# Attention loop of a transformer layer: the order of the attention-value, feed-forward, output-norm and transpose units changed

## The chip, the cores and the metric

The kernel runs on all eight cores of one Trainium2 chip, each core on its own two of the sixteen batch rows, without any exchange between cores. The metric is the device time of the slowest core, in microseconds (us). Times of single operations come from one profiled execution, read on its slowest core (core 6).

## What is computed

One layer, for x of 16 x 2048 x 1024 in float32: attention with 16 query heads and 2 key/value heads over a window of 256 positions, a residual with a layer norm, a complex-valued linear layer whose weights are unfolded from small factors, and again a residual with a layer norm.

```python
q = (x @ Wq + bq)...; k = (x @ Wk + bk)...; v = (x @ Wv + bv)...
scores = einsum('bgrsd,bgswd->bgrsw', qg, k_win)      # k_win: 256 neighbours
probs  = softmax(scores, axis=-1)
out    = einsum('bgrsw,bgswd->bgrsd', probs, v_win)
attn   = out @ Wo + bo
x  = layernorm(x + attn)
W_real = unfold(G1_R, G2_R); W_imag = unfold(G1_I, G2_I)   # 512 x 512
x_real, x_imag = split(x, 2, axis=-1)
ffn = concat([x_real @ W_real.T - x_imag @ W_imag.T + bias_real,
              x_real @ W_imag.T + x_imag @ W_real.T + bias_imag])
y  = layernorm(x + ffn)
```

## The kernel before

Each core takes its two batch rows b one after the other. A row of 2048 positions has 16 tiles of 128 positions. `emit_qkv(b, q)` projects four tiles at a time: it loads x, transposes it on PE (TensorE) and writes QT, KT and VB. Two such quarters are done ahead of the loop, the others behind iterations 5 and 9.

The loop over k = 0 to 17 is a software pipeline written out by hand. Iteration k works on three tiles at once: scores, exp and masks of tile S = k; attention-value products, their normalisation, the output projection and the first layer norm of tile P = k - 1; the feed-forward and the second layer norm of tile Q2 = k - 2. Every engine runs its own instructions strictly in the order in which the units are called, and waits on semaphores for the others; so the order of the calls is the schedule. No compiler changes it.

The units, with the engines that they use:

- `sc_unit(S, c, pair)` (L534): two score matmuls on PE for key block c (0 to 2) and head pair 0 or 1, into two PSUM banks that both pairs and all c share. `exp_unit` (L552): two exp passes on ACT (ScalarE), which free these banks. `mask_unit` (L568), for c = 0 and 2 only: two mask multiplications on POOL (GpSimd).
- `av_unit(P, quad)` (L591): twelve small matmuls for one quad of heads, into one of two PSUM banks (`quad % 2`). The bank must be free: its `normts_unit` of two quads earlier must have ended. The last matmul releases `recip_unit` (L609) and `normts_unit` (L619, four scalings), both on DVE (VectorE). In both kernels the order on DVE is recip 0, recip 1, norm 0, norm 1, and recip 2, recip 3, norm 2, norm 3.
- `attnT_unit(P)`: eight transposes of attn on PE (L641) into the bank pT, and a copy to attnT on DVE (L649). `wo_unit(P, half)` (L666 and the bias at L670): nine matmuls into the bank `pW[half]`; it waits for attnT and for the bank.
- `ln1_unit(P)`: two adds of the residual on DVE (L713), which free `pW[0]` and `pW[1]` and write pre1b; then `lnstats`: one pass over all of pre1b that sums the squares (L679) and four operations on one column (L682 to L689). `rstd1_unit`: Ln and Exp on ACT, three small operations on DVE.
- `x1t_unit(Q2)`: eight transposes of pre1b (L786), copy on DVE (L793). `statT_unit(Q2)`: two small transposes of the statistics (L762, L764), copy to srow on DVE (L770). `ffn_unit(Q2, half)` (L816, L820, L823): ten matmuls into `pW[half]`.
- `ln2out_unit(Q2)`: two adds out of `pW[half]` into pre2 on DVE (L838), which free the banks for wo; `lnstats` (L679 again, here with f32 input) and three more small operations; Ln and Exp on ACT (L865, L870); r2c (L877) and the output scaling (L884) on DVE; then the output DMA, issued from POOL's queue (L892), which waits for the scaling.

PE's order within a full iteration is: scores (0,0), x1t, av 0, scores (0,1), av 1, statT, ffn 0, scores (1,0), av 2, ffn 1, scores (1,1), av 3, attnT, scores (2,0), wo 0, scores (2,1), wo 1. DVE's order is: x1T copy, srow copy, recip and norm of quads 0 and 1, recip and norm of quads 2 and 3, attnT copy, ln2out, ln1, rstd1.

Of the kernel before, what the change touches and what calls it, by code (L numbers as in the profile page):

```python
# [18 lines left out]
def build_nc(debug=False):  # L19
# [139 lines left out]
    def ap3(base_ap, offset, dims):  # L159
        return AP(base_ap.tensor, offset, dims)  # L160

    def schedule(E):
# [439 lines left out]
        def recip_unit(b, S, quad):  # L602
            ring = S % 2
            i = None
            if cur == "v":
                E.wait(E.ev[f"av_{S % 2}_{quad}"])
                if quad == 0:
                    E.wait(E.res(f"attn{ring}")["f"])
                i = vec.reciprocal(Rrec[:, ring * 16 + quad * 4: ring * 16 + (quad + 1) * 4],  # L609
                                   ap3(pS[2 + quad % 2], 64, [[512, 128], [65, 4]]))  # L610
            E.inc("v", i)
# [285 lines left out]
        for b in range(NB):  # L897
            if b > 0:
                E.res("KTfree")["f"] = E.ev["lastAV"]["f"]
                E.res("VBfree")["f"] = E.ev["lastAV"]["f"]  # L900
            emit_qkv(b, 0)
            emit_qkv(b, 1)
            if b == 0:
                emit_wbuild()
            if debug and b == 0:
                if cur == "g":
                    gps.wait_ge(SEMH["s"], E.res("QT1")["r"][1])
                    gps.dma_start(dbg["dqt"], QT[:]).then_inc(SEMH["dc"], 16)
                E.c["dc"] += 16
            for k in range(18):  # L910
                S, P, Q2 = k, k - 1, k - 2
                if S < 16:
                    sc_unit(b, S, 0, 0)
                    exp_unit(b, S, 0, 0)
                if 0 <= Q2 < 16:
                    x1t_unit(b, Q2)
                if 0 <= P < 16:
                    av_unit(b, P, 0)
                if S < 16:
                    sc_unit(b, S, 0, 1)  # L920
                    exp_unit(b, S, 0, 1)
                    mask_unit(b, S, 0, 0)
                    mask_unit(b, S, 0, 1)
                if 0 <= P < 16:
                    av_unit(b, P, 1)
                if 0 <= Q2 < 16:
                    statT_unit(b, Q2)
                    ffn_unit(b, Q2, 0)
                if 0 <= P < 16:
                    recip_unit(b, P, 0)  # L930
                    recip_unit(b, P, 1)
                    normts_unit(b, P, 0)
                    normts_unit(b, P, 1)
                if S < 16:
                    sc_unit(b, S, 1, 0)
                    exp_unit(b, S, 1, 0)
                if 0 <= P < 16:
                    av_unit(b, P, 2)
                if 0 <= Q2 < 16:
                    ffn_unit(b, Q2, 1)  # L940
                if S < 16:
                    sc_unit(b, S, 1, 1)
                    exp_unit(b, S, 1, 1)
                if 0 <= P < 16:
                    av_unit(b, P, 3)
                    recip_unit(b, P, 2)
                    recip_unit(b, P, 3)
                    normts_unit(b, P, 2)
                    normts_unit(b, P, 3)
                    attnT_unit(b, P)  # L950
                if S < 16:
                    sc_unit(b, S, 2, 0)
                    exp_unit(b, S, 2, 0)
                    mask_unit(b, S, 2, 0)
                if 0 <= Q2 < 16:
                    ln2out_unit(b, Q2)
                if 0 <= P < 16:
                    wo_unit(b, P, 0)
                if S < 16:
                    sc_unit(b, S, 2, 1)  # L960
                    exp_unit(b, S, 2, 1)
                    mask_unit(b, S, 2, 1)
                if 0 <= P < 16:
                    wo_unit(b, P, 1)
                    ln1_unit(b, P)
                    rstd1_unit(b, P)
                if k == 5:
                    emit_qkv(b, 2)
                if k == 9:
                    emit_qkv(b, 3)  # L970
                if debug and b == 0 and k == 9:
                    if cur == "g":
                        gps.wait_ge(SEMH["s"], E.res("KT3")["r"][1])
                        gps.wait_ge(SEMH["v"], E.res("VB3")["r"][1])
                        gps.dma_start(dbg["dkt"], KT[:]).then_inc(SEMH["dc"], 16)
                        gps.dma_start(dbg["dvb"], VB[:]).then_inc(SEMH["dc"], 16)
                    E.c["dc"] += 32
            E.ev["lastAV"] = {"f": ("t", E.c["t"])}
# [88 lines left out]
```

## Time and profile before

| | us |
|---|---|
| median of two runs | 1486.08 |
| the two runs | 1473.71 and 1498.45 |
| the profiled execution, its own time | 1472.8 |
| its span on core 6 | 1471.2 |
| spans of the other cores | 1460.9 to 1466.3 |
| PE busy | 898.2 (61%) |
| DVE busy | 585.2 (40%) |
| ACT busy | 394.4 (27%) |
| POOL busy | 352.1 (24%) |

The span runs from the first to the last instruction of a core. All cores show a mean granted TensorE clock of 0.722 to 0.726 of the full 2.4 GHz. Matmuls are pipelined and their ends are modelled, so PE's busy time is not time at its peak. In the rows, "idle before" is the time that an engine did nothing ahead of an instruction, with what released it. About 265 us go by before the first attention tile is projected by wo; the two loops with the projections inside them make up the rest.

### The profile page before, as it was taken

The numbers are of one execution on the slowest core, as the hardware profiler recorded it, in microseconds if no ns is written. First come the engines' busy times: TensorE is split into PE (matmuls) and PEld (weight loads), VectorE is DVE, ScalarE is ACT, GpSimd is POOL, SyncE is SP. The second block draws the span as 40 slices with busy tenths as digits, with TensorE's granted clock in tenths as the row PEclk, the third lists the DMA queues.
The fourth block names the chain that finished last, engine by engine and source line by source line (L and its number), as shares of the span: only waits on it lengthen the run. The fifth ranks groups of instructions, "written<-read, shape, count | busy, mean of one in ns | idle before, by whom it ended". The sixth has DMA issues, their size and how long they took to land.

```text
span 1471.2 us, 17855 instructions; the slowest of 8 cores (1460.9 to 1471.2 us)
## 1 busy us (share of the span) xinstructions
PE 898.2 (61%) x4712; PEld 358.2 (24%) x4712; DVE 585.2 (40%) x1764; ACT 394.4 (27%) x675; POOL 352.1 (24%) x324
## 2 busy tenths in 40 slices
PE   0067235676587666676766476767477657675764
PEld 0032001222232223222222232222232223222221
DVE  0011442356414561544564111454415641456553
ACT  3332113322322223222220134222232232232210
POOL 0000003233312340332330103433213331233310
PEclk9997555667677777767676686767686768777766
DMA  5520000000100001000000200000200010000000
GB/s 140 175 69 1 0 1 0 1 15 30 72 1 15 15 30 57 16 15 15 15 30 15 100 29 1 15 15 16 72 1 15 29 65 8 15 16 29 16 15 29
DMA packets 15874, 44.57 MB, mean 30 GB/s; under 512 B 3091, under 2 KB 5539, under 8 KB 15782
## 3 DMA queue, kind: packets, MB, share of 16 engines
q0 software_dynamic: 9216, 33.56, 6.2%
q1 hardware_dynamic: 6566, 9.87, 2.4%
q8 instruction: 47, 0.77, 0.2%
q14 instruction: 45, 0.37, 0.1%
HBM read 26.65 MB, written 16.78 MB: 30 GB/s over the span
## 4 chain that ended last, share of the span: by engine, by line
PE 46%; DVE 24%; issue 11%; DMA 7%; ACT 7%; POOL 2%; DVEq 1%; SPq 0%; ACTq 0%; POOLq 0%
PE pW L816 12%; PE pW L440 9%; DVE scr L679 7%; PE pW L666 6%; DMA xs<-x 4%; PE pS L591 4%; DVE attn L619 4%; PE pS L534 4%; ACT EX L552 2%; DVE pre L838 2%; POOL EX L568 2%; PE pT L641 2%; DVE pre1b L713 2%; PE pW L820 2%; DMA xs<-wq 1%
## 5 line engine op out<-in xcount | busy, mean ns | idle before, releaser
L552 ACT ACTIVATE EX<-pS,expbias 128x512 bf16<-128x512 f32 x384 | 242.2, 681 | 361.2 <-PE pS L534 360.9
L568 POOL TENSOR_TENSOR EX<-EX,maskr_s 128x512 bf16<-128x512 bf16 x128 | 172.3, 1370 | 354.9 <-ACT EX L552 354.3
L568 POOL TENSOR_TENSOR EX<-EX,maskl_s 128x512 bf16<-128x512 bf16 x128 | 143.4, 1151 | 398.5 <-ACT EX L552 398.3
L666 PE MATMUL pW<-wo_sb,attnT 128*128 128x512 bf16 x512 | 175.3, 504 | 34.8 <-DVE pre L838 33.4
L534 PE MATMUL pS<-QT,KT 64*128 64x512 bf16 x384 | 118.6, 485 | 113.6 <-ACT EX L552 112.1
L440 PE MATMUL pW<-XT,wq_sb 128*128 128x512 bf16 x512 | 131.3, 424 | 9.2 <-DVE XT L420 9.2
L410 PE MATMUL pT<-identb,x_tm 128*128 128x128 bf16 x256 | 31.7, 302 | 156.7 <-ACT x_tm L400 142.5
L619 DVE TENSOR_SCALAR attn<-pS,Rrec 128x64 bf16<-128x64 f32 x512 | 110.0, 277 | 14.6 <-DVE Rrec L609 1.2
L609 DVE RECIPROCAL Rrec<-pS 128x4 f32<-128x4 f32 x128 | 20.0, 172 | 234.4 <-PE pS L591 233.4
L816 PE MATMUL pW<-wrt,x1T 128*128 128x512 bf16 x256 | 98.2, 526 | 17.4 <-DVE Rrec L609 14.8
L679 DVE SCALAR_TENSOR_TENSOR scr<-pre1b 128x1024 bf16<-128x1024 bf16 x32 | 92.6, 2893 | 3.3
L666 PEld LDWEIGHTS pW<-wo_sb,attnT 128*128 128x128 bf16 x512 | 55.6, 118 | 136.0 <-issue 114.4
L591 PE MATMUL pS<-VB,EX 128*128 128x65 bf16 x1536 | 82.3, 212 | 6.2 <-POOL EX L568 1.9
L499 DVE COPY VB<-pT 128x128 bf16<-128x128 bf16 x32 | 7.3, 228 | 194.4 <-PE pT L493 194.4
L641 PE MATMUL pT<-identb,attn 128*128 128x128 bf16 x256 | 30.8, 296 | 80.5 <-DVE attn L619 80.5
L591 PEld LDWEIGHTS pS<-VB,EX 128*128 128x128 bf16 x1536 | 66.8, 109 | 44.3 <-issue 44.0
L420 DVE COPY XT<-pT 128x1024 bf16<-128x1024 bf16 x32 | 22.1, 692 | 134.1 <-PE pT L410 134.1
L440 PEld LDWEIGHTS pW<-XT,wq_sb 128*128 128x128 bf16 x512 | 54.0, 107 | 84.7 <-issue 37.4
L449 ACT ACTIVATE QT<-pW,bq_sb 128x512 bf16<-128x512 f32 x64 | 44.0, 687 | 113.6 <-PE pW L440 113.6
L534 PEld LDWEIGHTS pS<-QT,KT 64*128 64x128 bf16 x384 | 24.1, 96 | 192.9 <-issue 191.6
L892 POOL DMA_DIRECT2D y<-outst x32 | 19.0, 595 | 197.6 <-DVE outst L884 194.1
L410 PEld LDWEIGHTS pT<-identb,x_tm 128*128 128x128 bf16 x256 | 24.2, 136 | 164.3 <-issue 164.3
(104 smaller groups left out, 929.9 us busy)
## 6 DMA issues: line engine op xcount, KB each, us to landing
xs<-x POOLq DMA_DIRECT2D x32, 512.0 KB, 4.5
y<-outst POOLq DMA_DIRECT2D x32, 512.0 KB, 3.0
wstage<-wq SPq DMA_DIRECT2D x4, 512.0 KB, 3.9
xs<-wq SPq DMA_DIRECT2D x4, 512.0 KB, 4.4
wstage<-wo SPq DMA_DIRECT2D x4, 512.0 KB, 4.2
xs<-wo SPq DMA_DIRECT2D x4, 512.0 KB, 4.4
wstage<-wk SPq DMA_DIRECT2D x1, 512.0 KB, 4.8
xs<-wv SPq DMA_DIRECT2D x1, 512.0 KB, 4.4
```

Of the source, the lines that this page charges most:

```text
L410: i = ten.transpose(pT[:, c * 128:(c + 1) * 128], x_tm[:, slot * D + c * 128: slot * D + (c + 1) * 128], identb[:]) if cur == "t" else None
L440: i = ten.matmul(pW[bank][:, :], wq_sb[:, c * 1024 + t * 128: c * 1024 + (t + 1) * 128], rhsXT(c), start=(c == 0), stop=(c == 7)) \
L449: i = sca.add(QT[:, parity * 4096 + t * 512: parity * 4096 + (t + 1) * 512], pW[bank][:, :], bq_sb[:, t:t + 1])
L534: i = ten.matmul(pS[quad % 2][:, :], lhsT, rhs, start=True, stop=True, tile_position=(rowbase, 0)) if cur == "t" else None
L552: i = sca.activation(EX[:, exi * 512:(exi + 1) * 512], pS[quad % 2][:, :], AF.Exp, bias=expbias[:])
L568: i = gps.tensor_mul(EX[:, exi * 512:(exi + 1) * 512], EX[:, exi * 512:(exi + 1) * 512], m[:]) \
L591: i = ten.matmul(pS[bank][:, hh * 65:(hh + 1) * 65], EX[:, exi * 512 + hh * 128: exi * 512 + (hh + 1) * 128], VB[:, (kb + 1) * 130 + g * 6 ...
L619: i = vec.tensor_scalar(attn[:, ring * 1024 + quadcol[quad] + hh * 64: ring * 1024 + quadcol[quad] + (hh + 1) * 64], ap3(pS[bank], hh * 65 ...
L641: i = ten.transpose(pT[:, c * 128:(c + 1) * 128], attn[:, ring * 1024 + c * 128: ring * 1024 + (c + 1) * 128], identb[:]) if cur == "t" el ...
L666: ten.matmul(pW[half][:, :], attnT[:, ring * 1024 + c * 128: ring * 1024 + (c + 1) * 128], wo_sb[:, c * 1024 + half * 512: c * 1024 + (hal ...
L679: lambda: vec.scalar_tensor_tensor(scr[:], pre_getter(), 1.0, pre_getter(), ALU.mult, ALU.mult, accum_out=stt[:, c0 + 2:c0 + 3]),
L816: ten.matmul(pW[half][:, :], x1T[:, ring * 1024 + c * 128: ring * 1024 + (c + 1) * 128], wsrc[:, wc * 512:(wc + 1) * 512], start=(c == 0), ...
```

## The change

Within the loop over k three things move; no unit is added, dropped or altered. `av_unit` of quad 1, with recip and norm of quads 0 and 1, and `av_unit` of quad 2 go behind ffn half 1 and the scores (1,1), directly ahead of `av_unit` of quad 3. `ln2out_unit` goes ahead of the scores, exp and masks (2,0). `attnT_unit` goes behind these, directly ahead of wo half 0.

```diff
-                if 0 <= P < 16:
-                    av_unit(b, P, 1)
                 if 0 <= Q2 < 16:
                     statT_unit(b, Q2)
                     ffn_unit(b, Q2, 0)
-                if 0 <= P < 16:
-                    recip_unit(b, P, 0)
-                    recip_unit(b, P, 1)
-                    normts_unit(b, P, 0)
-                    normts_unit(b, P, 1)
                 if S < 16:
                     sc_unit(b, S, 1, 0)
                     exp_unit(b, S, 1, 0)
-                if 0 <= P < 16:
-                    av_unit(b, P, 2)
                 if 0 <= Q2 < 16:
                     ffn_unit(b, Q2, 1)
                 if S < 16:
                     sc_unit(b, S, 1, 1)
                     exp_unit(b, S, 1, 1)
                 if 0 <= P < 16:
+                    av_unit(b, P, 1)
+                    recip_unit(b, P, 0)
+                    recip_unit(b, P, 1)
+                    normts_unit(b, P, 0)
+                    normts_unit(b, P, 1)
+                    av_unit(b, P, 2)
                     av_unit(b, P, 3)
                     recip_unit(b, P, 2)
                     recip_unit(b, P, 3)
                     normts_unit(b, P, 2)
                     normts_unit(b, P, 3)
-                    attnT_unit(b, P)
+                if 0 <= Q2 < 16:
+                    ln2out_unit(b, Q2)
                 if S < 16:
                     sc_unit(b, S, 2, 0)
                     exp_unit(b, S, 2, 0)
                     mask_unit(b, S, 2, 0)
-                if 0 <= Q2 < 16:
-                    ln2out_unit(b, Q2)
                 if 0 <= P < 16:
+                    attnT_unit(b, P)
                     wo_unit(b, P, 0)
```

PE's order becomes: scores (0,0), x1t, av 0, scores (0,1), statT, ffn 0, scores (1,0), ffn 1, scores (1,1), av 1, av 2, av 3, scores (2,0), attnT, wo 0, scores (2,1), wo 1. DVE's order becomes: x1T copy, srow copy, recip and norm of quads 0 and 1, recip and norm of quads 2 and 3, ln2out, attnT copy, ln1, rstd1.

## Rows read from the trace of the kernel before

**Rows 1.** The page's costliest groups: count, busy us, mean ns, idle before and releaser.
```profile
L666 PE MATMUL pW<-wo_sb,attnT 128*128 128x512 bf16 x512 | 175.3, 504 | 34.8 <-DVE pre L838 33.4
L679 DVE SCALAR_TENSOR_TENSOR scr<-pre1b 128x1024 bf16<-128x1024 bf16 x32 | 92.6, 2893 | 3.3
```

**Rows 2.** Stretches view: length, busy us (instructions) of each engine, PEclk, DMA share.
```profile
946.00:978.00 32.00, 22.09 (x116) 8.46 (x116) 16.81 (x54) 8.90 (x18) 10.59 (x9) 0.66 0.04 17
978.00:1007.00 29.00, 19.64 (x116) 7.57 (x116) 15.98 (x50) 8.07 (x16) 10.59 (x9) 0.74 0.05 19
```

**Rows 3.** Timeline, first half of an iteration: start us, length us, engine, line, [idle before].
```profile
959.87 1.16 PE L534 MATMUL pS<-QT,KT 64*128 64x512 bf16 x2 [4.36 <-ACT EX L552]
...
961.10 0.82 PE L591 MATMUL pS<-VB,EX 128*128 128x65 bf16 x12
...
961.85 0.27 PE L762 MATMUL pT<-identb,spair 128*1 128x128 bf16 x1
...
962.76 1.87 PE L816 MATMUL pW<-wrt,x1T 128*128 128x512 bf16 x4 [0.53 <-DVE Rrec L609]
...
967.23 0.61 PE L534 MATMUL pS<-QT,KT 64*128 64x512 bf16 x2
...
967.77 0.84 PE L591 MATMUL pS<-VB,EX 128*128 128x65 bf16 x12
...
968.42 1.90 PE L816 MATMUL pW<-wit,x1T 128*128 128x512 bf16 x4
```

**Rows 4.** Timeline, second half of the same iteration.
```profile
972.44 0.54 PE L591 MATMUL pS<-VB,EX 128*128 128x65 bf16 x12
...
973.09 0.18 DVE L609 RECIPROCAL Rrec<-pS 128x4 f32<-128x4 f32 x1 [4.19 <-PE pS L591]
973.38 1.82 DVE L619 TENSOR_SCALAR attn<-pS,Rrec 128x64 bf16<-128x64 f32 x8
...
976.65 0.69 DVE L649 COPY attnT<-pT 128x1024 bf16<-128x1024 bf16 x1 [1.44 <-PE pT L641]
...
977.26 0.68 DVE L838 SCALAR_TENSOR_TENSOR pre<-pW,pre1b 128x512 f32<-128x512 f32 x1
...
978.09 3.50 PE L666 MATMUL pW<-wo_sb,attnT 128*128 128x512 bf16 x8 [1.08 <-DVE pre L838]
...
984.00 0.39 PE L670 MATMUL pW<-bo_row,ones_row 1*128 1x512 bf16 x1
984.17 0.68 DVE L713 SCALAR_TENSOR_TENSOR pre1b<-pW,x_tm 128x512 bf16<-128x512 f32 x1
...
984.78 0.69 DVE L713 SCALAR_TENSOR_TENSOR pre1b<-pW,x_tm 128x512 bf16<-128x512 f32 x1
...
985.46 2.27 POOL L568 TENSOR_TENSOR EX<-EX,maskr_s 128x512 bf16<-128x512 bf16 x2
985.58 3.24 DVE L679 SCALAR_TENSOR_TENSOR scr<-pre1b 128x1024 bf16<-128x1024 bf16 x1
```

**Rows 5.** Timeline, four ffn matmuls at the higher granted clock.
```profile
999.30 1.02 PE L816 MATMUL pW<-wit,x1T 128*128 128x512 bf16 x4
```

**Rows 6.** Timeline, second batch: k = 1, without ln2out, and the start of k = 2.
```profile
917.87 0.69 DVE L649 COPY attnT<-pT 128x1024 bf16<-128x1024 bf16 x1 [1.45 <-PE pT L641]
...
918.91 3.57 PE L666 MATMUL pW<-wo_sb,attnT 128*128 128x512 bf16 x8 [0.67 <-DVE attnT L649]
...
924.51 2.27 POOL L568 TENSOR_TENSOR EX<-EX,maskr_s 128x512 bf16<-128x512 bf16 x2 [3.03 <-ACT EX L552]
...
926.65 1.23 DVE L679 SCALAR_TENSOR_TENSOR scr<-pre1b 128x1024 bf16<-128x1024 bf16 x1
...
930.68 1.16 PE L534 MATMUL pS<-QT,KT 64*128 64x512 bf16 x2 [2.70 <-ACT EX L552]
```

**Rows 7.** Timeline, ln2out in k = 16, its first add and what follows it on DVE.
```profile
1433.76 0.68 DVE L838 SCALAR_TENSOR_TENSOR pre<-pW,pre1b 128x512 f32<-128x512 f32 x1
...
1440.15 0.68 DVE L713 SCALAR_TENSOR_TENSOR pre1b<-pW,x_tm 128x512 bf16<-128x512 f32 x1
```

## Prediction

> **What bounds the kernel now.** I read the page's groups and the stretches view first, then the timeline of whole iterations of the attention loop, because no engine is full: in two adjacent iterations (946 to 978 and 978 to 1007 us) PE is busy 22.1 of 32 us and 19.6 of 29 us, DVE 16.8 and 16.0, POOL and ACT about 10 and 8 to 9, at a mean granted clock of 0.66 and 0.74 of full speed [rows 2]. So the period is a chain that hands over between engines, and the order of the units decides it. Followed in the timeline from one DVE statistics pass (L679) to the next, the chain is: the pass over pre1b and the small operations behind it, rstd1 on ACT, then the first exp pair that ACT holds behind rstd1, then the second score pair, for which PE has idled 4.36 us [rows 3]; from there PE is nearly solid: av1, the two transposes of statT, ffn half 0, scores, av2, ffn half 1, scores, av3 [rows 3, 4]. Behind av3 the last four-head groups are normalised on DVE (973.38 to 975.21), PE transposes attn, DVE copies attnT at 976.65, adds the first half of pre2 at 977.26, and wo half 0 starts on PE at 978.09 [rows 4]. While PE works through wo half 0, the scores and wo half 1 (to 984.39), DVE does the rest of ln2out: it runs from 977.26 to the first pre1b add at 984.17, 6.91 us [rows 4]. This is the overlap to look at: 6.91 us of DVE lies beside 6.3 us of PE. Over the kernel PE has waited for the pre2 add before wo only 33.4 us in 512 matmuls [rows 1].
>
> The last row of [rows 4] shows a second thing. The bf16 pass over pre1b takes 3.24 us, while POOL has masked since 985.46; where POOL was through by then it takes 1.23 us [rows 6]. Its mean over 32 is 2.893 us [rows 1]; four of the 32 (k = 1 and k = 16 of each batch) are short ones, so the other 28 have a mean of (92.6 - 4 x 1.23) / 28 = 3.13 us.
>
> **The change part by part.** No instruction is added or dropped; three things move, in 15 iterations per batch that have both P and Q2 (k = 2 to 16), and partly in k = 1.
>
> (a) *av1 goes behind ffn0, ffn1 and both scores of column 1, av2 behind it.* In front, PE gets to statT and ffn0 earlier by the av1 slot, 961.85 - 961.10 = 0.75 us, and to the scores after ffn1 earlier by the av2 slot, 968.42 - 967.77 = 0.65 us, together 1.40 us [rows 3]. Behind, av1, av2 and av3 now stand in a row, but only two PSUM banks hold them: av2 (bank of quad 0) must wait for the norm of quad 0, and that stands in DVE's order behind the reciprocal of quad 1, which waits for av1. Before, ffn0 lay over this norm. From rows 4: av start to its reciprocal 973.09 - 972.44 = 0.65; reciprocal to norm 0.29; four of the eight scalings that take 1.83 us, 0.92; hand-over from DVE to PE 0.26 (an estimate: norms end at 975.21, and 8 transposes of about 1.0 us plus their hand-over to the copy at 976.65 leave 0.2 to 0.4); av3 another 0.92 behind av2, when the norm of quad 1 is done; and from av3's start to the end of the last norm 975.21 - 972.44 = 2.77. Sum from av1's start: 0.65 + 0.29 + 0.92 + 0.26 + 0.92 + 2.77 = 5.81 us, where av3 alone took 2.77. So the last norm ends 5.81 - 2.77 - 1.40 = 1.64 us later. The bounds are 1.40 us earlier (no norm wait at all) and 4.4 us later (0.75 + 0.65 not won because something else holds the scores, the 3.04 us of waits whole, and a PE clock that falls in them, some 0.3 us per av). I take +1.6. Recip0 now waits on nothing but keeps its place; queued behind recip1 on DVE are only the norms and ln2out.
>
> (b) *ln2out goes ahead of attnT.* PE issues attn's transposes as before, and score pair (2,0) ahead of them, but DVE holds the attnT copy until ln2out has ended, and that includes the trip to ACT for rstd2. PE's next instruction, wo half 0, waits for that copy; nothing is left to put under the wait, since the score pair has gone ahead and everything else is behind wo in PE's order. Length of ln2out on DVE: 6.91 us with POOL masking beside it [rows 4], 6.39 us in the k = 16 iteration where POOL has nothing to mask (1433.76 to 1440.15) [rows 7]. ln2out also goes ahead of exp(2,0) on ACT and of the masks of (2,0) on POOL. On ACT its rstd2 pair now stands in front of exp(2,0), which so starts only near ln2out's end (before, exp(2,1) stood there in the same way). On POOL its output DMA, which waits for the output scaling, stands in front of the masks of (2,0), so these can't run beside ln2out's pass: I take the short 6.39. Who waits for these two delayed operations? Scores (2,1) need exp(2,0)'s banks, but come a wo half later; av of the next iteration needs the masks some 10 us later. Both are covered by wo; uncovered, the exp pair would cost its 1.27 us and the two masks 2.3. From the start of the copy to the first wo matmul, unhindered, 918.91 - 917.87 = 1.04 us [rows 6]. So last norm to wo half 0 becomes 6.39 + 1.04 = 7.43 us plus a gap of 0.05, where it was 978.09 - 975.21 = 2.88: +4.6 us. Bounds: +5.1 with the 6.91; below, the wait can't be under the 6.39 of one in-order engine, so +4.6 is the lower one too.
>
> (c) *What is given back.* First, the two pre1b adds. Now the second one waits for DVE: wo half 1 ends at 984.39, the add starts at 984.78 [rows 4], while about 0.2 us is the plain hand-over; with ln2out gone from there, 0.2 us come back (0 to 0.4). Second, the pass over pre1b. Before, POOL's queue held the masks of (2,1) until the output DMA of ln2out was issued, so they ran from 985.46 under the pass [rows 4]. Afterwards that DMA is issued as wo half 0 begins, the masks of (2,0) follow it (2.3 us), and those of (2,1) follow wo half 0 at the distance of the iteration that has no ln2out: 924.51 - 918.91 = 5.6 us behind its start, ended at 926.78, with the pass at 926.65 taking 1.23 us [rows 6]. So 3.13 - 1.23 = 1.9 us come back. Bounds 0 (the masks collide again) and 1.9. I take all of it, because the geometry is that of an iteration the trace has. What was hidden behind the pass is the third item: PE's idle of 4.36 us ahead of (0,1) shrinks to about 2.5.
>
> The Trainium skill (SBUF — State Buffer, the section on the shared port pair) says that a DVE operation with two SBUF inputs and a GpSimd operation that reads SBUF hold the port pair by turns, the later one blocked for the whole of the other. By that rule the pass is short once the masks start far enough ahead; 3.24 and 1.23 us agree with it, and it would give the same 1.9 us.
>
> Sum for a full iteration: 1.64 + 4.60 - 0.2 - 1.9 = 4.1 us, and I add 0.2 us for the slower clock in which av3 may stand after the new gaps (a value between 0 and 0.6): 4.3 us. There are 14 such iterations in a batch, k = 2 to 15: 28 x 4.3 = 120 us. k = 16 has no masks to be rid of: 1.6 + 4.6 = 6.2, twice, 12 us. k = 1 has only (a): 1.6, twice, 3 us. Sum +136 us. The profiled execution has a span of 1471.2 us and took 1472.8 us, which gives 1609, rounded to **1610 us**. The median of the two runs shown is 1486.08 us; the lower one, 1473.71, is the one that the profiled execution matches, so I forecast for such executions. Ahead of the loops (weights, projections) nothing changes.
>
> **The rivals.**
> 1. *The pass stays long.* If the masks of (2,1) still overlap the pass, 1.9 us are not given back: 4.3 + 1.9 = 6.2 us in 28 iterations, 174 + 15 = 189 us, 1662 us. For it: scores (2,1) stay between the halves of wo, so masks end within 0.2 us of the pass's start [rows 6], and a slow first half of wo half 1 or a slower exp moves this. Against: in that very geometry the pass was short.
> 2. *The granted clock stays up over ffn0.* Now PE comes to ffn half 0 after 4.36 us of idling, and its ten matmuls plus statT's release run 962.76 to 967.23, 4.47 us; its first four take 1.87 us, where four at the higher level take 1.02 [rows 3, 5], the clock at 1.2 and at 2.4 GHz. All ten would take 4.47 x 1.02 / 1.87 = 2.4 us. A shorter idle (2.5 us) and halves that follow each other closely could keep it up: 2.1 us back, plus 0.3 for the score pair. 4.3 - 2.4 = 1.9 us, 53 + 15 = 68 us, 1541 us. Against: behind an idle of only 2.70 us, at 930.68, the score pair took 1.16 us, as long as behind the 4.36 us [rows 3, 6].
> 3. *The other side, no slower: the clock stays up also over wo.* Wo half 0 takes about 4 us at the low level [rows 4] and about 2.1 at the high one; if both ffn0 and wo half 0 ran at 2.4 GHz, 4.3 - 2.4 - 1.9 = 0 us per iteration remained, and with 15 us of the edges 1488 us, 1.0% more. It decides only if 3.3 of the 4.3 us are given back, since 2% is 29.5 us, 1 us per iteration. Against: wo now stands behind the longest idle of all, about 6.2 us between the transposes and wo, and even behind 1 us of it the row shows the low level.
> 4. *The clock falls everywhere.* If the new 6.2 us idle also leaves wo half 1 at the low level, and the av waits do the same to part of ffn1, some 2.5 us come on top: 6.8 x 28 + 15 = 205, 1678 us.
>
> The Trainium skill (TensorE: Matmul & The Clock Gate, the table on why this matters for kernels) advises unbroken matmul bursts so that the array keeps its higher clock. It speaks for gathering the two ffn halves and thus for rival 2, and against the new wait ahead of wo; no row here shows the two halves together at the high level from their start.
>
> **How the numbers follow.** Likeliest, 1610 us, 0.68 (its own range 1580 to 1640). Rival 1 0.13, rival 2 0.09, rival 3 0.04, rival 4 0.06. The range 1575 to 1665 leaves out rivals 2, 3 and 4, 0.19. A measurement of this kernel can tell about 2% from no change. Slower by over 2%: all but rival 3, 0.95. Within 2%: 0.04. Faster 0.01: nothing in the sum reaches it, as both gathered edits shorten PE's order by 1.4 us only.
>
> **What would show it.** In the profile after: the attnT copy starts within 0.1 us of the end of the output scaling of ln2out (L884's operation) and not before it; wo half 0 has an idle of about 6 us before it whose releaser is that copy, over 170 us in total; av2 idles about 1.5 us behind av1 with the norm as releaser; the mean of the pass over pre1b falls from 2.89 to about 1.25 us; the loop's period is 33 to 36 us instead of 29 to 32; the chain of waits has a larger DVE share and a smaller PE share. The forecast is wrong if the copy gets in before ln2out, if the mean of the pass stays near 3 us (rival 1), or if the mean granted clock rises above 0.74 (rivals 2 and 3) or falls below 0.66 (rival 4).

## The result, and the profile after

The changed kernel takes 1660.03 us (median of 11 runs, 1643.15 to 1679.52), the kernel before, run beside it, 1472.77 us. The ratio is 1.126, with a 95% interval of 1.122 to 1.130: slower by 187 us, where 137 were forecast. It lies inside the stated range of 1575 to 1665. The ratio leaves out the runs in a slower state that some executions of any kernel fall into, four of the changed kernel's and two of the other's.

The page's groups of the changed kernel (count, busy us, mean ns, idle us before and releaser) answer to [rows 1]:

```profile
PE 933.9 (56%) x4712; PEld 367.5 (22%) x4712; DVE 521.5 (31%) x1764; ACT 394.0 (24%) x675; POOL 324.1 (20%) x324
L666 PE MATMUL pW<-wo_sb,attnT 128*128 128x512 bf16 x512 | 180.5, 516 | 183.0 <-DVE attnT L649 183.0
L591 PE MATMUL pS<-VB,EX 128*128 128x65 bf16 x1536 | 83.0, 213 | 75.1 <-DVE attn L619 62.9
```

PE's wait ahead of wo is now 183.0 us and its releaser the attnT copy; before it was 34.8 us behind the pre2 add. A wait of 62.9 us behind the normalisation, ahead of the av matmuls, is new; the page of the kernel before has 6.2 us of idle there:

```profile
L591 PE MATMUL pS<-VB,EX 128*128 128x65 bf16 x1536 | 82.3, 212 | 6.2 <-POOL EX L568 1.9
```

The view of one source line, L679, gives minimum, median and maximum of the pass over pre1b in ns:

```profile
L679 DVE SCALAR_TENSOR_TENSOR scr<-pre1b x32: 1224/1226/1481, 273.8 to 1626.7; 128x1024 bf16<-128x1024 bf16 x32
```

It was 2893 ns in the mean [rows 1]. The timeline of an iteration (core 5, start us, length us) shows where each stands; it answers to [rows 3, 4]:

```profile
1070.33 0.68 DVE L838 SCALAR_TENSOR_TENSOR pre<-pW,pre1b 128x512 f32<-128x512 f32 x1
1070.66 1.01 PE L641 MATMUL pT<-identb,attn 128*128 128x128 bf16 x8 [1.94 <-DVE attn L619]
...
1077.07 0.68 DVE L649 COPY attnT<-pT 128x1024 bf16<-128x1024 bf16 x1
1077.73 0.60 POOL L892 DMA_DIRECT2D y<-outst  x1 [20.79 <-DVE outst L884]
1078.00 3.57 PE L666 MATMUL pW<-wo_sb,attnT 128*128 128x512 bf16 x8 [6.33 <-DVE attnT L649]
1078.35 2.26 POOL L568 TENSOR_TENSOR EX<-EX,maskr_s 128x512 bf16<-128x512 bf16 x2
...
1083.63 2.27 POOL L568 TENSOR_TENSOR EX<-EX,maskr_s 128x512 bf16<-128x512 bf16 x2 [3.01 <-ACT EX L552]
...
1086.29 1.23 DVE L679 SCALAR_TENSOR_TENSOR scr<-pre1b 128x1024 bf16<-128x1024 bf16 x1
...
1090.04 0.37 PE L534 MATMUL pS<-QT,KT 64*128 64x512 bf16 x1 [2.39 <-ACT EX L552]
1090.61 0.58 PE L534 MATMUL pS<-QT,KT 64*128 64x512 bf16 x1 [0.20 <-ACT EX L552]
...
1092.03 1.87 PE L816 MATMUL pW<-wrt,x1T 128*128 128x512 bf16 x4 [0.53 <-DVE Rrec L609]
...
1097.04 1.89 PE L816 MATMUL pW<-wit,x1T 128*128 128x512 bf16 x4
...
1101.48 0.54 PE L591 MATMUL pS<-VB,EX 128*128 128x65 bf16 x12
...
1102.42 1.83 DVE L619 TENSOR_SCALAR attn<-pS,Rrec 128x64 bf16<-128x64 f32 x8
...
1103.96 0.70 PE L591 MATMUL pS<-VB,EX 128*128 128x65 bf16 x12 [1.94 <-DVE attn L619]
...
1104.96 0.82 PE L591 MATMUL pS<-VB,EX 128*128 128x65 bf16 x12 [0.31 <-DVE Rrec L609]
```

From ln2out's first add to the attnT copy are 6.74 us here, in which DVE runs ln2out, the trip to ACT included; in 25 of 30 iterations it is 6.38 or 6.39 us. Wo half 0 follows 0.93 us behind. The masks of (2,1) end before the pass over pre1b starts. Both ffn halves start at the lower clock in this iteration (1.87 and 1.89 us for four matmuls), as in the iteration of [rows 3]; what is new is how often that happens (below). The clock fell between the two scores (0,1), 0.37 and 0.58 us, behind 2.39 us of idle.

To compare whole kernels, I cut each period of the loop at the same six events in the timeline of the slowest core and took means, over the 26 of 31 periods that hold neither a projection nor the change of batch. "Pass" is the length of the pass over pre1b. The sections are: pass start to rstd1; rstd1 to the first ffn matmul; the ffn stretch (first matmul of half 0 to the end of half 1); end of ffn to the last norm; last norm to wo half 0; wo half 0 to the second pre1b add. The last 0.8 us, the add itself, are the same everywhere. The kernels with names that begin with x are the experiments of the next section.

```
                   pass | to rstd1 | to ffn |  ffn  | to norm | to wo | to add | period
before             2.97 |   4.49   |  3.83  |  7.73 |   3.02  |  2.85 |  6.82  |  29.54
after              1.24 |   2.75   |  3.01  |  8.21 |   6.78  |  7.29 |  6.88  |  35.72
x1_av_only         3.05 |   4.57   |  3.01  |  8.79 |   6.81  |  2.88 |  6.75  |  33.61
x2_ln2_only        1.23 |   2.74   |  3.83  |  7.85 |   3.02  |  7.29 |  6.78  |  32.32
x3_attnT_back      1.98 |   3.50   |  3.01  |  7.41 |   6.79  |  2.88 |  9.40  |  33.80
x4_norm0_first     1.24 |   2.75   |  3.01  |  7.99 |   5.64  |  7.30 |  6.67  |  34.18
x5_fill_wo         1.24 |   2.75   |  3.00  |  7.93 |   6.73  |  7.30 |  5.47  |  33.99
x8_fill_av0        1.24 |   2.75   |  2.93  |  6.49 |   6.71  |  7.68 |  6.68  |  34.05
x12_after_fills    1.24 |   2.76   |  2.73  |  5.33 |   6.68  |  7.61 |  4.84  |  30.76
x6_spdma           1.69 |   3.21   |  4.21  |  6.61 |   3.02  |  3.23 |  6.51  |  27.59
x7_before_fill     3.02 |   4.53   |  3.76  |  7.78 |   3.02  |  2.84 |  6.80  |  29.54
x9_before_fill16   2.92 |   4.44   |  3.48  |  5.69 |   3.02  |  2.79 |  6.81  |  27.02
x10_spdma_fill     1.54 |   3.06   |  3.63  |  5.68 |   3.02  |  2.83 |  6.98  |  25.99
x11_spdma_fill2    1.75 |   3.27   |  3.69  |  5.82 |   3.02  |  2.49 |  6.63  |  25.71
```

Before to after: -1.74 - 0.82 + 0.48 + 3.76 + 4.44 + 0.06 = +6.18 us. In 26 periods that is 161 us; the four periods with a projection grew by 3.7 to 6.4 us (18 together), the one over the change of batch by 6.2.

The cores of the changed kernel lie further apart than those of the kernel before (1461 to 1471 us), and in the order of their clocks. Two lines of the view of the cores:

```profile
core 3: 1621.6 us, clock 0.707
core 5: 1655.7 us, clock 0.690
```

On core 3 the same cut gives a period of 34.50 us with an ffn stretch of 7.28; on core 5, 35.72 and 8.21. Nearly all else is equal. The stretches view (length, busy us of the engines, clock, DMA) and the four-matmul groups show one iteration of core 5, then one of core 3:

```profile
1086.00:1123.40 37.40, 23.23 (x116) 8.57 (x116) 13.93 (x52) 8.36 (x16) 9.59 (x9) 0.63 0.04 15
1248.00:1282.00 34.00, 19.89 (x116) 7.84 (x116) 13.83 (x52) 8.39 (x16) 9.50 (x10) 0.70 0.04 16
1258.76 1.04 PE L816 MATMUL pW<-wit,x1T 128*128 128x512 bf16 x4
```

Most iterations settle near a period of 34.0 or one of 37.5 us and stay there for several in a row. Long ffn stretches, of 9.0 us or more, make 15 of the 26 on core 5 and 4 of the 26 on core 3; in the kernel before they make 8 of 26. In the short kind the clock is up again when ffn half 1 begins (1.04 us for four matmuls, against 1.89), and ffn takes 6.9 us instead of 9.2; the rest of the difference is in wo, 6.5 against 7.5. The time of the kernel is that of the core that spent most iterations in the long kind.

### The profile page after: what moved, and what is told of

Its sections match the earlier page's. It is cut to its first block, busy times and chain, and to the rows that moved or that the text cites. A ratio compares the mean times of both kernels' runs of the same rounds, so it can differ in the third digit from the quotient of the medians.

```text
span 1655.7 us, 17855 instructions; the slowest of 8 cores (1621.6 to 1655.7 us)
## 1 busy us (share of the span) xinstructions
PE 933.9 (56%) x4712; PEld 367.5 (22%) x4712; DVE 521.5 (31%) x1764; ACT 394.0 (24%) x675; POOL 324.1 (20%) x324
## 4 chain that ended last, share of the span: by engine, by line
PE 49%; DVE 23%; issue 12%; ACT 6%; DMA 6%; DVEq 1%; POOL 1%; SPq 0%; ACTq 0%; POOLq 0%
PE pW L816 12%; PE pW L666 10%; PE pW L440 8%; DVE attn L619 5%; PE pS L534 5%; DVE scr L679 5%; PE pS L591 4%; DMA xs<-x 3%; DVE pre L838 2%; ACT EX L552 2%; PE pW L820 2%; PE pW L670 1%; DVE attnT L649 1%; DVE Rrec L609 1%; DVE pre1b L713 1%
## 5 line engine op out<-in xcount | busy, mean ns | idle before, releaser
L666 PE MATMUL pW<-wo_sb,attnT 128*128 128x512 bf16 x512 | 180.5, 516 | 183.0 <-DVE attnT L649 183.0
L568 POOL TENSOR_TENSOR EX<-EX,maskr_s 128x512 bf16<-128x512 bf16 x128 | 144.7, 1153 | 111.5 <-ACT EX L552 110.9
L591 PE MATMUL pS<-VB,EX 128*128 128x65 bf16 x1536 | 83.0, 213 | 75.1 <-DVE attn L619 62.9
L816 PE MATMUL pW<-wrt,x1T 128*128 128x512 bf16 x256 | 107.2, 566 | 17.4 <-DVE Rrec L609 13.8
L713 DVE SCALAR_TENSOR_TENSOR pre1b<-pW,x_tm 128x512 bf16<-128x512 f32 x64 | 44.3, 692 | 207.1 <-PE pW L670 202.4
L865 ACT ACTIVATE st<-st 128x1 f32<-128x1 f32 x32 | 6.5, 203 | 343.1 <-DVE st L853 343.1
L816 PE MATMUL pW<-witn,x1T 128*128 128x512 bf16 x128 | 60.2, 624 | 0.0
```

The source lines that it names most:

```text
L568: i = gps.tensor_mul(EX[:, exi * 512:(exi + 1) * 512], EX[:, exi * 512:(exi + 1) * 512], m[:]) \
L591: i = ten.matmul(pS[bank][:, hh * 65:(hh + 1) * 65], EX[:, exi * 512 + hh * 128: exi * 512 + (hh + 1) * 128], VB[:, (kb + 1) * 130 + g * 6 ...
L666: ten.matmul(pW[half][:, :], attnT[:, ring * 1024 + c * 128: ring * 1024 + (c + 1) * 128], wo_sb[:, c * 1024 + half * 512: c * 1024 + (hal ...
L713: i = vec.scalar_tensor_tensor(pre1b[:, ring * 1024 + half * 512: ring * 1024 + (half + 1) * 512], pW[half][:, :], 1.0, x_tm[:, slot * D + ...
L816: ten.matmul(pW[half][:, :], x1T[:, ring * 1024 + c * 128: ring * 1024 + (c + 1) * 128], wsrc[:, wc * 512:(wc + 1) * 512], start=(c == 0), ...
```

## The experiments

My theory before the first runs: the loss is made of hand-over waits (DVE holds the attnT copy; av2 waits for its bank), and an additional clock loss over ffn comes from the long idle ahead of wo. Rivals: the gathering itself costs the clock; or one of the two edits is free.

**One edit alone.** `x1_av_only` is the kernel before with only the av units gathered:

```diff
... (the same calls are gone from their earlier places)
                 if 0 <= P < 16:
+                    av_unit(b, P, 1)
+                    recip_unit(b, P, 0); recip_unit(b, P, 1)
+                    normts_unit(b, P, 0); normts_unit(b, P, 1)
+                    av_unit(b, P, 2)
                     av_unit(b, P, 3)
```

> The kernel before with the av units gathered, and ln2out and attnT where they were. Theory 1 (each moved unit costs its own hand-over waits, the clock penalty of the ffn stretch comes from the long idle ahead of wo): scores to ffn 0.8 us shorter, ffn stretch 0.65 us shorter, last av group 3.7 us longer, pass over pre1b still 3 us: +2.3 us in 30 iterations, +68 us, ratio 1.045. Rival (the gathering itself brings the slower clock over the ffn halves): the ffn stretch is 0.5 us longer and not shorter, +3.4 us, ratio 1.07. Rival (gathering is free, because PE has all of its work earlier): ratio 1.00.

Measured: 1.086 (1.082 to 1.090). Of the table's sections, scores to ffn (-0.82) and the wait for the norms (+3.79) came as expected; the pass kept its 3 us. But the ffn stretch is 1.06 us longer where its order alone should make it 0.65 shorter: 1.7 us of clock, in a kernel that has no long idle ahead of wo, and whose idle ahead of scores (0,1) is as long as before (4.25 us in the mean). So my theory (1.045) is refuted and the rival (1.07) holds, with a still larger loss: the gathering itself loses the clock. Which part of it does, the waits behind ffn or the av matmuls that are missing between its halves, was not tried apart.

`x2_ln2_only` is the kernel before with ln2out ahead of scores (2,0) and attnT behind their masks:

```diff
-                    attnT_unit(b, P)
+                if 0 <= Q2 < 16:
+                    ln2out_unit(b, Q2)
                 if S < 16:
                     sc_unit(b, S, 2, 0); exp_unit(b, S, 2, 0); mask_unit(b, S, 2, 0)
-                if 0 <= Q2 < 16:
-                    ln2out_unit(b, Q2)
                 if 0 <= P < 16:
+                    attnT_unit(b, P)
                     wo_unit(b, P, 0)
```

> The kernel before with ln2out ahead of scores, exp and masks (2,0) and attnT behind them; the av units where they were. Theory 1: last norm to wo half 0 4.4 us longer (7.3 us), pass over pre1b 1.2 us instead of 3.0 and so 1.75 us back, and 1.1 us more of the ffn stretch at the lower clock: +3.8 us in 28 iterations, ratio 1.075. Rival (the clock penalty comes from the gathering): +2.7 us, ratio 1.055. Rival (the whole of the loss is this wait and the gathering costs nothing): ratio 1.12.

Measured: 1.050 (1.045 to 1.054). Last norm to wo is 7.29 us (+4.44), the pass 1.23 us, and the ffn stretch 7.85, near the 7.73 of before. So this edit costs +2.78 us per period and next to no clock over ffn: the rival's +2.7 and not my theory's +3.8. The two ratios add to 1.136, the changed kernel has 1.126: the parts are nearly additive.

**Undoing one wait in the changed kernel.** `x3_attnT_back` puts attnT ahead of ln2out again, and leaves ln2out ahead of scores, exp and masks (2,0):

```diff
                     normts_unit(b, P, 3)
+                    attnT_unit(b, P)
                 if 0 <= Q2 < 16:
                     ln2out_unit(b, Q2)
...
-                    attnT_unit(b, P)
                     wo_unit(b, P, 0)
```

> The changed kernel with attnT ahead of ln2out again, ln2out still ahead of scores, exp and masks (2,0). Theory (the attnT copy behind ln2out is the wait, and the short pass is owed to it): last norm to wo 7.3 back to 2.9 us; but exp (2,0) stands behind rstd2 on ACT, so scores (2,1) and wo half 1 come about 1 us later (wo to second add 7.9 us), and all four right masks stand behind the output DMA on POOL, so the pass over pre1b meets them and takes 4 us or more instead of 1.2. Sum near -0.5 us per iteration against the changed kernel, ratio to the kernel before 1.10 to 1.12. Rival (the pass is short for another reason and ACT's order doesn't matter): -4.4 us per iteration, ratio near 1.04.

Measured: 1.092 (1.087 to 1.097), a little better than the expected 1.10 to 1.12. The wait ahead of wo is gone (2.88 us), but 2.5 of the 4.4 us are lost again in wo to add (9.40), because ln2out's place ahead of exp (2,0) now costs. The pass is 0.7 us longer and the ffn stretch 0.8 shorter. Its timeline:

```profile
1053.88 1.25 ACT L552 ACTIVATE EX<-pS,expbias 128x512 bf16<-128x512 f32 x2
1054.14 0.16 DVE L877 TENSOR_TENSOR r2c<-rstd 128x1 f32<-128x1 f32 x1 [0.85 <-ACT rstd L870]
1054.41 0.81 DVE L884 TENSOR_SCALAR outst<-pre,st,r2c 128x1024 f32<-128x1024 f32 x1
1054.69 1.16 PE L534 MATMUL pS<-QT,KT 64*128 64x512 bf16 x2 [0.99 <-ACT EX L552]
...
1055.78 3.60 PE L666 MATMUL pW<-wo_sb,attnT 128*128 128x512 bf16 x8
```

Scores (2,1) wait 0.99 us for the exp that ACT holds behind rstd2, and wo half 1 then runs at the lower clock, 3.60 us for eight, as slow as wo half 0 in [rows 4]. The pass over pre1b was only 1.98 us in the mean and not 4: wo half 1 was so late that the masks were often through. Where it was not late, it met them, 3.56 us:

```profile
340.31 4.47 POOL L568 TENSOR_TENSOR EX<-EX,maskr_s 128x512 bf16<-128x512 bf16 x4
...
342.31 3.56 DVE L679 SCALAR_TENSOR_TENSOR scr<-pre1b 128x1024 bf16<-128x1024 bf16 x1
```

`x4_norm0_first` is the changed kernel with the norm of quad 0 ahead of the recip of quad 1:

```diff
                     recip_unit(b, P, 0)
-                    recip_unit(b, P, 1)
                     normts_unit(b, P, 0)
+                    recip_unit(b, P, 1)
                     normts_unit(b, P, 1)
```

> The changed kernel with norm of quad 0 ahead of recip of quad 1 on DVE. Theory (av2 waits for its bank because norm 0 stands behind recip 1, which waits for av1): av2 starts without the 1.94 us idle, av3 waits about 1 us for norm 1 instead; last av group about 1.0 us shorter, 30 us in all, ratio to the kernel before 1.105, to the changed kernel 0.98. Rival (the av waits are covered by something else): no difference, 1.126.

Measured: 1.097 (1.093 to 1.102), 46 us less than the changed kernel (1614.35 against 1660.03 us). The section to the last norm falls by 1.14 us; the ffn stretch and wo give 0.2 each, from the clock. In its timeline av1 and av2 are one group, and the wait, 1.57 us, has moved to av3:

```profile
1080.44 0.91 PE L591 MATMUL pS<-VB,EX 128*128 128x65 bf16 x24
...
1082.92 0.82 PE L591 MATMUL pS<-VB,EX 128*128 128x65 bf16 x12 [1.57 <-DVE Rrec L609]
```

**The clock itself.** Seven kernels put matmuls on PE whose results nobody reads into an idle that is there anyway. The bank pB is used by the projections alone. These are extra work, and nothing of the computation is left out:

```diff
+        def fill_unit(n):
+            if cur == "t":
+                E.wait(E.res("pB")["f"])
+                for c in range(n):
+                    ten.matmul(pB[:, :], wk_sb[:, 0:128],
+                               wq_sb[:, (c % 16) * 512:(c % 16 + 1) * 512], start=True, stop=True)
```

`x5_fill_wo` calls `fill_unit(12)` in the changed kernel between attnT and wo half 0.

> The changed kernel with 12 matmuls of 512 columns put on PE between the attn transposes and wo half 0, into a PSUM bank that is free there; their results are used by nothing, the output is unchanged. They take 5.1 us at the lower clock and 2.6 at the higher, and lie inside the wait of 6.1 us. Theory (the wait ahead of wo is DVE's, and PE's idle costs clock on top): last norm to wo stays 7.3 us, wo to second add falls from 6.9 to about 4.5, as wo half 0 runs at the higher clock; -2.3 us in 30 iterations, 70 us, ratio to the kernel before 1.075. Rival (the clock doesn't answer to such filling): no change, 1.125; or slower, if the fillers overrun the wait.

Measured: 1.091 (1.085 to 1.097), 50 us less than the changed kernel. The wait stays 7.30 us, as it is DVE's. Wo to add falls from 6.88 to 5.47 in the mean and not to 4.5, since it came out at 4.85 in half of the periods and near 6.5 in most others.

`x8_fill_av0` calls `fill_unit(6)` in the changed kernel behind av 0.

> The changed kernel with 6 such unused matmuls behind av 0, in the idle of 2.4 us. Theory (the long period of 37.5 us against 34.0 is the ffn stretch at 9.2 instead of 6.9 us, by the clock): the ffn stretch falls to about 5, scores to ffn by 0.3, -3 us and more in 28 iterations, ratio to the kernel before 1.06, and the cores' spans come together. Rival: no change, 1.126.

Measured: 1.093 (1.087 to 1.100). The ffn stretch was 4.89 us in one iteration and 8.12 in the next, by turns. The six took their 1.3 us and left 1.1 us of idle. So the clock over ffn answers to the filling, in half of the iterations; the expected 1.06 was missed. The section to wo is 0.4 us longer here (from the copy's start to the first wo matmul 1.32 us, not 0.94), for which I have no cause.

`x12_after_fills` has 9 behind av 0 and 20 ahead of wo:

> The changed kernel with 9 unused matmuls behind av 0 and 20 between the attn transposes and wo half 0. Theory (the changed kernel's loss is 4.7 us of hand-overs per iteration and the rest is clock): the ffn stretch stays at 4.9 us in every iteration, where x8 had 4.9 and 8.1 by turns, and wo to second add at 4.85: period about 30.5 us, ratio to the kernel before 1.02. Rival (the clock can't be kept up in both places): as x8 or x5, 1.09.

Measured: 1.044 (1.042 to 1.047), 122 us less than the changed kernel, with a mean clock of 0.799 to 0.810 on its cores. Wo half 0 takes 1.89 us in its timeline, and ffn four matmuls 1.02:

```profile
1026.66 2.10 PE L901 MATMUL pB<-wq_sb,wk_sb 128*128 128x512 bf16 x9
1029.25 0.37 PE L534 MATMUL pS<-QT,KT 64*128 64x512 bf16 x1 [0.48 <-ACT EX L552]
...
1030.93 1.02 PE L816 MATMUL pW<-wrt,x1T 128*128 128x512 bf16 x4 [0.53 <-DVE Rrec L609]
...
1043.84 6.82 PE L901 MATMUL pB<-wq_sb,wk_sb 128*128 128x512 bf16 x20
1050.49 1.89 PE L666 MATMUL pW<-wo_sb,attnT 128*128 128x512 bf16 x8
```

The period of 30.76 us is what was expected; the ratio is 0.02 above it. I had forgotten the projections, whose periods did not get shorter (71.5 to 71.7 us), and the first pass over pre1b starts 11 us later (284.8 us, not 273.8). The 20 also overrun the wait when they begin at the lower clock (6.82 us), so that wo starts 1.41 us behind the start of the attnT copy (1049.08 us) and not 0.93. So extra work gets back 4.96 of the changed kernel's 35.72 us, nearly all of it in the ffn stretch (2.9) and in wo to add (2.0). It is not all the change's doing, as the next run shows.

In the kernel before, `x7_before_fill` calls `fill_unit(8)` behind av 0, and `x9_before_fill16` calls `fill_unit(16)`:

> The kernel before with 8 such unused matmuls on PE behind av 0, in the idle of 4.36 us ahead of scores (0,1). They take 1.7 us at the higher clock, 3.4 at the lower. Theory (the ffn stretch is slow because PE idles ahead of it): scores to ffn 3.8 falls to about 3.2, the ffn stretch from 7.7 to 5.5 or 6, together -2.5 us in 28 iterations, 70 us, ratio 0.953. Rival (the clock over the ffn halves is set by what comes later, or doesn't answer): 1.00.

> The kernel before with 16 unused matmuls of 512 columns behind av 0, where x7 had 8. They take about 3.5 us of the 4.36 us of idle at the higher clock. Theory (x7 changed nothing because its eight took 1.7 us and left 2.7 us of idle, behind which the clock fell as before): now the clock stays up, the ffn stretch falls from 7.7 to 5.5 us or below and the scores to ffn from 3.8 to 3.0, -3 us in 28 iterations, 80 us, ratio 0.945. Rival (the clock over the ffn halves doesn't answer to filling in this kernel): 1.00; if the fillers run at the lower clock they take 6.9 us and the kernel is slower.

Measured: x7 1.002 (1.000 to 1.004), x9 0.965 (0.962 to 0.968). First x7, then x9, in their timelines:

```profile
983.02 1.89 PE L901 MATMUL pB<-wq_sb,wk_sb 128*128 128x512 bf16 x8
...
987.63 0.40 PE L534 MATMUL pS<-QT,KT 64*128 64x512 bf16 x1 [2.72 <-ACT EX L552]
988.21 0.58 PE L534 MATMUL pS<-QT,KT 64*128 64x512 bf16 x1 [0.18 <-ACT EX L552]
...
990.51 1.87 PE L816 MATMUL pW<-wrt,x1T 128*128 128x512 bf16 x4 [0.53 <-DVE Rrec L609]
```

```profile
923.05 3.62 PE L901 MATMUL pB<-wq_sb,wk_sb 128*128 128x512 bf16 x16
927.65 0.37 PE L534 MATMUL pS<-QT,KT 64*128 64x512 bf16 x1 [0.98 <-ACT EX L552]
...
930.24 1.02 PE L816 MATMUL pW<-wrt,x1T 128*128 128x512 bf16 x4 [0.53 <-DVE Rrec L609]
```

Behind 2.72 us of idle the clock falls in the middle of the score pair (0.40, then 0.58 us) and ffn is as slow as ever; behind 0.98 us it stays up and ffn's first four take 1.02 us. In x9 the ffn stretch is 5.5 us or less in 24 of 26 periods; in the other two it is 8.67, behind 0.90 and 0.96 us of idle, so a short idle did not protect it always. The gain was 2.52 us per period where 3 were expected. Three of the four projection periods gave some of it back (70.3 to 70.8 us, where they took 66.7 to 67.8), and the timeline of PE shows why. Behind a projection there is no idle ahead of scores (0,1) to fill, and the sixteen stand in PE's way; first the kernel before, then x9:

```profile
592.31 0.82 PE L591 MATMUL pS<-VB,EX 128*128 128x65 bf16 x12
593.06 0.84 PE L534 MATMUL pS<-QT,KT 64*128 64x512 bf16 x2
```

```profile
580.26 5.16 PE L901 MATMUL pB<-wq_sb,wk_sb 128*128 128x512 bf16 x16
585.35 0.39 PE L534 MATMUL pS<-QT,KT 64*128 64x512 bf16 x2
```

The nine of x12 do the same there. With the idles filled, the two kernels stand at 27.02 (x9) and 30.76 us (x12): without most of the clock loss, the changed order still costs 3.7 us per period.

**The other finding, used.** `x6_spdma` is the kernel before with the output DMA on SP's queue, which is otherwise empty in the loop:

```diff
-            if cur == "g":
+            if cur == "sync":
                 E.wait(ev_out)
-            i = gps.dma_start(y_d[...], outst[...]) if cur == "g" else None
+            i = syn.dma_start(y_d[...], outst[...]) if cur == "sync" else None
```

> The kernel before with the output DMA issued from SP's queue and not from POOL's. Theory (the pass over pre1b is long because the masks (2,1) wait behind that DMA on POOL and then meet it): the masks start about 1.5 us earlier, the pass falls from 3.0 to about 1.7 us or less; -1.3 us in 28 iterations, 36 us, ratio 0.975. Rival (the pass is long for another reason): 1.00.

Measured: 0.9505 (0.946 to 0.956). The timeline shows the masks ahead of the DMA issue, 1.9 us before the pass, and the pass at 1.86 us:

```profile
1114.03 2.65 POOL L568 TENSOR_TENSOR EX<-EX,maskr_s 128x512 bf16<-128x512 bf16 x2 [2.48 <-ACT EX L552]
...
1114.64 0.33 SPq L892 DMA_DIRECT2D y<-outst  x1
...
1115.91 1.86 DVE L679 SCALAR_TENSOR_TENSOR scr<-pre1b 128x1024 bf16<-128x1024 bf16 x1
```

The pass gave the 1.3 us expected. Nearly as much again came from the clock: the ffn stretch fell from 7.73 to 6.61 us. PE idled 3.05 us ahead of the scores (0,1) and not 4.36, but that this is the reason is not shown, for the score pair behind it still took 1.16 us, as in [rows 3]. That the clock would gain was not in the expectation, hence 0.9505 for 0.975. The sections to ffn and to wo grew by 0.38 us each, without a cause in these rows.

`x10_spdma_fill` adds `fill_unit(12)` behind av 0 to x6; `x11_spdma_fill2` adds to that `fill_unit(9)` behind av 3:

> The kernel before with the output DMA on SP's queue (x6) and 12 unused matmuls behind av 0, in an idle of 3.05 us. Theory: the two gains add, ffn stretch from 6.6 to 5.5 us, scores to ffn 0.5 us shorter: -1.6 us in 28 iterations on x6, ratio to the kernel before 0.92. Rival (x6 has taken the clock gain already): 0.95.

> As x10, with 9 more unused matmuls behind av 3, in the idle of 2.5 us ahead of the attn transposes. At the higher clock they take 2.0 us. Theory (wo half 0 runs at the lower clock because of that idle): wo to second add from 6.5 to about 5; on x10 another -1.5 us in 30 iterations, ratio 0.89, unless DVE, which needs 6.9 us for ln2out beside the two halves of wo, is then the bound: in that case no more than 0.1 us is gained. Rival (fillers at the lower clock overrun): slower than x10.

Measured: x10 0.930 (0.928 to 0.932), x11 0.922 (0.920 to 0.925). x11, at 1358.00 us, is the fastest of all and beats both kernels. The first filling gave 31 us where some 45 were expected (0.92), the second 12 us, near the alternative in its expectation and far from 0.89: wo to add only falls from 6.98 to 6.63 us. DVE's ln2out beside it, about 6.9 us in [rows 4], is the bound: in x11 DVE waited for PE ahead of the pre1b adds 4 times in 64, 9.0 us in all.

## Why the prediction was right, and where it was off

- **The number: right, in part by luck.** 1660 is inside the range, but outside 1580 to 1640, the likeliest case's own. The range reached to 1665 for rival 1 (1662), the pass that stays long, and that did not come: the pass was short. What made up the same 50 us was the clock over ffn and the wait for the norms.
- **(b), the attnT copy behind ln2out: right.** Forecast +4.6 us from last norm to wo, measured +4.44 in the changed kernel and in x2 alone. ln2out took 6.38 or 6.39 us up to the copy in 25 of 30 iterations, the forecast's short length of 6.39; the copy to wo took 0.93 where 1.04 and a gap of 0.05 were forecast. The wait's releaser is the copy, 183.0 us in total ("over 170").
- **(c), the short pass: right.** Forecast -1.9 us, measured -1.74. It followed from one iteration that the trace of before had [rows 6]. x6 shows the same by another way. What was to come back between the two adds (-0.2) did not: +0.06.
- **(a), PE's gains in front: right.** -0.82 to ffn where 0.75 was forecast.
- **(a), the wait for the norms: too small.** Forecast 5.81 - 2.77 = +3.04, measured +3.76, and +3.79 in x1 alone. Means over the 26 periods part the 0.72. The largest piece is the hand-over from DVE to av2, for which I took the 0.26 us of the transposes: from norm's start to av2 are 1.56 us, where 0.92 + 0.26 = 1.18 was the sum, 0.38 more. The packed trace's records of PE's waits show what fills it: ahead of av2 stand six waits one behind the other (bank, VB twice, three EX), ahead of the transposes two. The first of the six, for the bank, is recorded at 1103.32, the last at 1103.85, and over the kernel the median distance from one such wait to the next is 0.106 us, though the later ones are long satisfied. From the first wait to the matmul are 0.66 us ahead of av2 and 0.22 ahead of the transposes. From av2 to av3 are 0.98 us (0.92 forecast). The rest, 0.28, is in av3 itself: from its start to the end of the last norm 3.05 us (2.77 forecast), as it runs at the lower clock (0.82 us for the twelve, against 0.54 in [rows 4]). For this the sum had 0.2 us.
- **The clock over ffn: a term put at nothing.** The sum had 0.2 us for the clock (0 to 0.6), all of it in av3, and there it came. For the ffn halves it had none. The ffn stretch should have lost 0.65 us with av2's slot; it gained 0.48, so 1.13 us per period are clock, and 1.7 in x1. Rival 2 expected the opposite, a clock that stays up because the idle ahead of (0,1) shrinks: it shrank to 2.39 us, and that was still enough for the clock to fall. This speaks against rival 2, and against the advice of the Trainium skill cited there (TensorE: Matmul & The Clock Gate, the table on why this matters for kernels) as far as it was to help this order: the two ffn halves now stood together but for one score pair, and lost clock, 8.21 us where 7.08 would have been the old speed. Rival 4, a fall of the clock where the row of before had the higher level, is the direction that came, at under half its price.
- **The sum.** 0.72 + 1.13 for these two terms, 0.26 for the adds and 0.16 for the smaller gain of the pass, less 0.16 for the copy's wait and 0.07 for PE's earlier start, make 2.04 us per period; 0.2 of it was in the sum already. 4.3 + 1.84 = 6.14, and 6.18 were measured. In 26 to 28 periods that is the 50 us between 1610 and 1660.

The two kinds of period, 34.0 and 37.5 us, differ by the clock, and the core that spends most periods in the long kind carries the time. The trace of before has periods between 27.5 and 31.8 us, also with an ffn stretch of 6.4 to 9.5 us, but there the cores' spans stay within 11 us.

What stays open: why the gathering makes the long ffn stretches more frequent, and why one core settles in the short and another in the long kind.

## What to carry to other kernels

In a schedule written out by hand, ask of each unit that is moved ahead on one engine's list who waits for the unit behind it: the ln2out block put 4.4 us ahead of wo because the single copy behind it released all of PE's remaining work, and gave back only 1.7 in the pass. Where two buffers serve four users, put other work between the users: three in a row cost 3.8 us here. And where PE idled in each iteration, the matmuls behind the idle paid for it a second time in clock. Filling nearly all of the idle took 122 us off the changed kernel (x12), while undoing a single wait by order took 46 or 52 (x4, x3).

## What the runs showed of the hardware that I had not expected

- Unused matmuls paid: 16 of 512 columns in a 4.36 us idle made the kernel 3.5% faster, 8 of them nothing. The idle that is left ahead of the real work went with it: in the rows shown 2.72 us and 2.39 us were followed by the lower level, 0.98 and 0.48 us were not. With 1.1 us left, x8 had both, by turns, and x9 fell twice in 26 with under 1 us. More filling also means more work on PE ahead of the idle; these runs do not tell the two apart.
- Each wait of PE for a semaphore takes its time even where it is long satisfied: 0.106 us from one to the next (the median of the 1095 pairs in the changed kernel that follow each other within 0.2 us). Six in a row ahead of av2 make 0.66 us from the first to the matmul, two ahead of the transposes 0.22.
- One DMA issue on POOL's queue, 0.6 us of work, cost 5% of the kernel, about half of it through the clock: it waited for DVE, held two mask multiplications behind it, and these then blocked the DVE pass for up to 2 us in each full iteration, 3.24 us against 1.23 (2.97 in the mean). The Trainium skill (SBUF — State Buffer, the section on the shared port pair) describes the block; the trace agrees, and in the other order too. Where DVE's pass falls between POOL's two masks, the two masks take 3.25 us and not 2.26, as in x6's timeline:

```profile
1108.31 3.25 POOL L568 TENSOR_TENSOR EX<-EX,maskr_s 128x512 bf16<-128x512 bf16 x2 [11.22 <-ACT EX L552]
...
1108.97 1.58 DVE L679 SCALAR_TENSOR_TENSOR scr<-pre 128x1024 bf16<-128x1024 f32 x1
```
